# A DLRM tower on one core: two pieces of pairs a tile instead of four, table rests kept in PSUM, a last tile in quarters, and the next tile's rows selected between a tile's products and its sums

## The chip, the cores and the metric

One core of a Trainium2 chip. The metric is the device time of one execution in microseconds (us), lower is better; for the kernel before it is given as the median of three runs. The program's engines are PE (TensorE, matmul), DVE (VectorE), ACT (ScalarE), POOL (GpSimd) and SP (SyncE), each with its own in-order instruction stream, and DMA queues. They wait for each other through counting semaphores (`wait_ge`).

## The reference, cut to what matters

B = 2048 samples, F = 32 categorical fields, D = 16 numbers a table row, 16 dense features. In the kernel's field order, 6 fields have tables of 1000 rows, 5 of 1250, 4 looked up on chip of the 12500-row kind (the others stay in DRAM), and the rest have 12500 or 125000 rows.

```python
e = stack([tbl_f[ids[:, f]] for f in range(32)], axis=1)      # 2048 x 32 x 16
z = sum(e[:, row, :] * e[:, col, :], axis=2)                   # all 496 pairs of fields
h = concatenate([z, dense_ctx], axis=1)                        # 2048 x 512
h = maximum(h @ W_top1 + b_top1, 0)                            # 512 -> 512
h = maximum(h @ W_top2 + b_top2, 0)                            # 512 -> 256
y = h @ W_top3                                                 # 256 -> 1
```

## The kernel before, in words

The batch is cut into 16 tiles of 128 samples (samples on partitions); two tiles are a half (256 samples, 8 halves).

**Rows from DRAM.** 17 of the 32 fields are gathered by POOL with one indirect DMA each (L273), so 17 a tile and 272 in all, in the order of the tiles, into `emb`, a ring of SLOTS = 4 tiles. POOL may go to tile t once the products of tile t-4 are done (L270).

**Rows from tables on chip.** The other 15 fields (the three kinds of LOOK_UP, L694: 1000, 1250 and 12500 rows) are looked up by matmul. The row number is split into a block number and a place within the block. SP broadcasts the block numbers of a half to all partitions (`wide`, L221); ACT makes one-hots from them, in an Abs (`distance`, L285) and a Relu (`one_hot`, L293), two tiles at a time; the first half's one-hots and the small kinds' of the second come from DVE (L467). The last kind (12500 rows) has 10 blocks, the two small kinds 2 each. The float32 tables are split once, at the start, into three bf16 parts: ACT casts the high part (L363), DVE subtracts it in place from the table in SBUF (L449), ACT casts the middle part (L357), DVE subtracts again and writes the low part (L458). PE multiplies one-hots with parts into `rows_ps` (`look_up`, L571, 186 matmuls a tile), and DVE picks the right place within the block: `select` multiplies by a mask (L479) and sums (L488), in four groups, one a PSUM bank, into `emb`. Semaphore `masked` tells PE that a bank is free for the next tile's look-up, `looked_up` tells DVE that it is full.

**Pairs.** ACT's `spread(t)` (L304 to L312) waits for the gathered and the selected rows of tile t, copies the 32 rows to PSUM (`emb_ps`, two buffers) and repeats half of them behind the tile in `emb`. DVE's `pairs(t)` (L529) multiplies the PSUM copy with the tile shifted by 1 to 16 fields, in four pieces of up to four shifts (2048 products each, L509, L514), into three buffers `prod`, and sums over D (L524) into `z`. The order is multiply 0, multiply 1, reduce 0, multiply 2, reduce 1, multiply 3, reduce 2, reduce 3. DVE runs `select(t + 1)` and then `pairs(t)`; for tile 0 `select(1)` lies inside `pairs(0)`.

**Layers.** PE's loop for t = 0 to 15 (L671): transpose the sums of tile t-1 (L586; ACT copies them to `zT`, L320), look up tile t+2, then on even t the first layer of the half before (L642), on odd t its second layer (L653) and output (L664). ACT's loop (L378): `copy_sums(t-1)`, three steps of one-hots, `spread(t+1)`, then the remaining one-hots of the half t//2+2 mixed with the layers' Relu (L333, L341) and the copy of y (L347). One-hots are made in loops 0 to 11 only. SP issues `load_wide(half)` when the one-hots of the half two before are done, and then loads the dense features of tiles 2·half and 2·half+1, each of which waits until a tile's sums in the 4-slot `z` were transposed (L257); the next `load_wide` stands behind them in SP's order.

**The last tile.** Two of its four pieces aren't reduced on DVE but summed by PE (`summed`, L582: 16 matmuls with the identity, each run as two passes), the other two are reduced on DVE and transposed. PE does the layers of tiles 12 and 13, then those of tile 14 alone, and between them the pieces of tile 15; the first layer of tile 15 (L624) is accumulated piece by piece.

Of the kernel before, what the change touches and what calls it, by code (L numbers as in the profile page):

```python
# [6 lines left out]
P = 128  # L7
TILES = 2
SLOTS = 4
PIECES = 4  # L10
PROD_BUFFERS = 3

PLAIN = ((0, False), (1, False), (2, False), (3, False))
ALTERNATING = ((0, True), (1, False), (2, True), (3, False))
# [19 lines left out]
def dlrm_tower(nc, kinds, dense, ids, ids_by_half, looked_tables, gathered_tables, consts, w1, b1, w2, b2, w3,  # L34
# [15 lines left out]
    assert K1 == PIECES and K2 == 4 and K3 == 2 and PAIRS + ND == K1 * P and F * PIECES == P  # L50
# [5 lines left out]

    DISTANCES = [list(range(PIECES * k + 1, min(PIECES * k + 5, F // 2))) for k in range(PIECES)]

    PLANS = [PLAIN] * LAST_TILE + [ALTERNATING]


    GROUPS = []
    for n, k in enumerate(kinds):
        lot = 512 // (k.inner * D)
        lots = -(-k.fields // lot)
        lot = -(-k.fields // lots)
        GROUPS += [(n, f, min(f + lot, k.fields)) for f in range(0, k.fields, lot)]

    LATE = [g for g, (n, _, _) in enumerate(GROUPS) if n == LAST]
    EARLY = [g for g, (n, _, _) in enumerate(GROUPS) if n != LAST]  # L70


# [12 lines left out]

    def number_of(tile, at):

        return PIECES * tile + at

    def reduced_up_to(tile, at):  # L90

        return sum(not on_pe for t in range(tile) for _, on_pe in PLANS[t]) + sum(
            not on_pe for _, on_pe in PLANS[tile][:at + 1])

    with ExitStack() as ctx:
# [15 lines left out]
        z = sb("z", [P, SLOTS, K1 * P])  # L111
        prod = sb("prod", [P, PROD_BUFFERS, P * D])
# [12 lines left out]
        rows_in = sb("rows_in", [HALVES * LOOKED, HALF], I32)  # L125
        scaled_rows = sb("scaled_rows", [HALVES * LOOKED, HALF])
        numbers = sb("numbers", [HALVES * LOOKED, HALF], F16)
# [3 lines left out]
        parts = [sb(f"parts_{k.name}", [P, k.fields * k.outer, 3, k.inner * D], BF16) for k in kinds]  # L131
        mask = [sb(f"mask_{k.name}", [P, B // P, k.fields, k.inner], BF16) for k in kinds]
        picked = [sb(f"picked{g}", [P, (end - f) * D, kinds[n].inner]) for g, (n, f, end) in enumerate(GROUPS)]
# [7 lines left out]
        prod_flat = prod[:, :, :].rearrange("p b c -> p (b c)")  # L141
        zT_flat = zT[:, :, :, :].rearrange("p b c n -> p (b c n)")
        raw_small = [held[:, :, :].rearrange("p m n -> p (m n)") for held in (h1, w2_sb)]

        def raw_of(n, lot):
            k = kinds[n]
            width = k.inner * D
            held, first = (raw_small[n], 0) if n < LAST else (prod_flat, 0)
            if n == LAST and lot.stop * width > PROD_BUFFERS * P * D:
                held, first = zT_flat, lot.start  # L150
            return held[0:k.rows, (lot.start - first) * width:(lot.stop - first) * width].rearrange(
                "p (a c) -> p a c", c=width)

        tables = []
        for n, k in enumerate(kinds):
            lot = k.fields if k.outer * k.inner < P // 2 else 1
            tables += [(n, slice(f * k.outer, (f + lot) * k.outer)) for f in range(0, k.fields, lot)]

        emb_ps = [psum(f"emb_ps{i}", [P, F * D]) for i in range(2)]
        mlp_ps = [psum(f"mlp_ps{i}", [P, 2 * HALF]) for i in range(2)]  # L160
        rows_ps = [psum(f"rows_ps{g}", [P, 512]) for g in range(len(GROUPS))]

        zT_ps = mlp_ps[0][:, :].rearrange("p (c n) -> p c n", n=P)
        y_ps = mlp_ps[1][:, HALF:HALF + TILES]
# [64 lines left out]
        def _(sp):  # L229
# [14 lines left out]
            for tile in range(SLOTS):  # L244
                load_dense(sp, tile)
# [520 lines left out]
```

## Time and profile before

| | us |
|---|---|
| median of 3 runs (lowest, highest) | 411.83 (410.06, 412.24) |
| the profiled execution's own time | 412.14 |
| span of that execution in the trace | 410.3 |
| DVE busy | 354.8 (86%) |
| PE busy (matmul) | 317.1 (77%) |
| POOL busy | 271.9 (66%) |
| ACT busy | 265.5 (65%) |
| mean granted TensorE clock | 0.892 of full |

A busy time is the sum over the whole span; a timeline row gives start, duration, engine, line, operation, output and inputs, the count of merged instructions, and in brackets how long the engine had been idle before it and what ended that. Times are from the start of the span. Consecutive instructions of an engine overlap a little, so the cost of one in a queue is read from start to start.

### The profile page before, as it was taken

How to read it: one execution, taken by the hardware profiler on the slowest of the kernel's cores; microseconds unless marked ns; L12 is line 12 of the kernel's file. 1: busy time of each engine (PE TensorE's matmuls, PEld its weight loads, DVE VectorE, ACT ScalarE, POOL GpSimd, SP SyncE). 2: the span in 40 equal slices, each digit the busy share in tenths (PEclk: the TensorE clock that was granted, in tenths of full speed). 3: DMA queues.
4: the chain of work that ended last, by engine and by line, in shares of the span. 5: the costliest groups of instructions: out<-in, count | busy, mean ns of one | idle time of the engine just before them, and what ended most of it. 6: DMA issues, size and time to landing. Idle time of an engine off the chain costs nothing.

```text
span 410.3 us, 8535 instructions
## 1 busy us (share of the span) xinstructions
PE 317.1 (77%) x3598; PEld 296.8 (72%) x3598; DVE 354.8 (86%) x312; ACT 265.5 (65%) x280; POOL 271.9 (66%) x276
## 2 busy tenths in 40 slices
PE   0229920991999699969996999697969996758996
PEld 0229920991989598959896989697968995546996
DVE  4798994089999999999999999999999999999040
ACT  2464809999699859986998699859993021121112
POOL 5789777777777777777777777777777777600000
PEclk9999975797799979997999799979996999575999
DMA  7877100110311030113011300130101100100000
GB/s 185 260 204 252 10 7 7 9 10 6 105 7 11 6 105 8 10 9 105 6 11 7 106 8 10 7 106 6 11 6 10 8 8 6 8 0 0 2 1 1
DMA packets 17519, 16.89 MB, mean 41 GB/s; under 512 B 9964, under 2 KB 15196, under 8 KB 17482
## 3 DMA queue, kind: packets, MB, share of 16 engines
q1 hardware_dynamic: 8499, 14.04, 11.2%
q0 software_dynamic: 8704, 2.25, 7.1%
q8 instruction: 28, 0.46, 0.5%
q10 hardware_dynamic: 279, 0.07, 0.1%
q14 instruction: 9, 0.07, 0.1%
HBM read 16.27 MB, written 0.07 MB: 40 GB/s over the span
## 4 chain that ended last, share of the span: by engine, by line
DVE 60%; issue 12%; POOL 11%; PE 11%; ACT 3%; DMA 1%; DVEq 0%; ACTq 0%
DVE prod L509 28%; DVE z L524 22%; POOL emb L273 11%; DVE emb L488 5%; DVE picked L479 5%; PE rows_ps L571 3%; PE mlp_ps L653 3%; PE emb_ps L582 2%; PE mlp_ps L582 2%; ACT hot L293 1%; DVE prod L514 1%; PE mlp_ps L642 1%; ACT hot L285 1%; PE rows_ps L624 1%; DMA emb<-table,ids_all 1%
## 5 line engine op out<-in xcount | busy, mean ns | idle before, releaser
L273 POOL DMA_INDIRECT emb<-table,ids_all x255 | 240.8, 944 | 77.7 <-issue 77.7
L571 PE MATMUL rows_ps<-parts,hot 125*128 125x160 bf16 (+2 forms) x2976 | 188.6, 232 | 46.0 <-ACT hot L293 19.0
L571 PEld LDWEIGHTS rows_ps<-parts,hot 125*128 125x128 bf16 x2976 | 186.4, 106 | 47.2 <-ACT hot L293 19.3
L509 DVE TENSOR_TENSOR prod<-emb_ps,emb 128x2048 f32<-128x2048 f32 x64 | 135.9, 2144 | 12.2 <-PE emb_ps L582 12.2
L524 DVE TENSOR_REDUCE z<-prod 128x128 f32<-128x2048 f32 (+1 forms) x62 | 135.4, 2204 | 0.0
L285 ACT ACTIVATE hot<-wide,const 125x1024 bf16<-125x1024 f16 (+2 forms) x94 | 111.5, 1222 | 19.5 <-DMA wide<-numbers_dram 19.5
L293 ACT ACTIVATE hot<-hot,const 125x2048 bf16<-125x2048 bf16 (+2 forms) x59 | 103.7, 1779 | 0.1
L642 PE MATMUL mlp_ps<-zT,w_sb 128*128 128x256 f32 (+1 forms) x256 | 60.0, 392 | 7.4 <-ACT h L333 6.8
L642 PEld LDWEIGHTS mlp_ps<-zT,w_sb 128*128 128x128 f32 x256 | 48.5, 203 | 16.7 <-ACT h L333 9.2
L479 DVE TENSOR_TENSOR picked<-rows_ps,mask 128x384 f32<-128x384 f32 (+1 forms) x64 | 29.4, 516 | 17.8 <-PE rows_ps L571 17.7
L273 POOL DMA_INDIRECT emb<-table,ids_first x17 | 30.8, 1813 | 7.2 <-issue 4.9
L653 PE MATMUL mlp_ps<-h,w_sb 128*128 128x256 f32 (+1 forms) x144 | 32.6, 384 | 1.3 <-ACT zT L320 0.8
L311 ACT COPY emb_ps<-emb 128x512 f32<-128x512 f32 x16 | 9.3, 584 | 32.8 <-DMA emb<-table,ids_all 27.8
L653 PEld LDWEIGHTS mlp_ps<-h,w_sb 128*128 128x128 f32 x144 | 26.6, 205 | 5.3 <-issue 1.1
L488 DVE TENSOR_REDUCE emb<-picked 128x96 f32<-128x384 f32 (+1 forms) x64 | 28.8, 510 | 0.0
L586 PE MATMUL mlp_ps<-ident,z 128*128 128x128 f32 x61 | 12.9, 347 | 18.3 <-issue 18.1
L333 ACT ACTIVATE h<-mlp_ps,b_sb 128x256 f32<-128x256 f32 (+1 forms) x32 | 14.3, 449 | 18.8 <-PE mlp_ps L642 18.8
L664 PEld LDWEIGHTS mlp_ps<-w_sb,h 128*128 128x128 f32 x64 | 10.0, 236 | 21.1 <-issue 17.7
L664 PE MATMUL mlp_ps<-w_sb,h 128*128 128x1 f32 x64 | 10.6, 284 | 18.1 <-ACT h L341 18.1
L586 PEld LDWEIGHTS mlp_ps<-ident,z 128*128 128x128 f32 x61 | 8.7, 178 | 21.1 <-issue 20.8
L341 ACT ACTIVATE h<-mlp_ps,b_sb 128x256 f32<-128x256 f32 (+1 forms) x18 | 7.5, 447 | 15.1 <-PE mlp_ps L653 15.1
L320 ACT COPY zT<-mlp_ps 128x512 f32<-128x512 f32 x15 | 8.6, 574 | 9.4 <-PE mlp_ps L586 9.4
(42 smaller groups left out, 101.2 us busy)
## 6 DMA issues: line engine op xcount, KB each, us to landing
wide<-numbers_dram SPq DMA_DIRECT2D x8, 960.0 KB
emb<-table,ids_all POOLq DMA_INDIRECT x255, 2.3
prod<-tables SPq DMA_DIRECT2D x3, 700.0 KB
w_sb<-w SPq DMA_DIRECT2D x1, 1024.0 KB, 5.3
zT<-tables SPq DMA_DIRECT2D x1, 700.0 KB
w_sb<-w SPq DMA_DIRECT2D x1, 512.0 KB, 6.3
w_sb<-tables SPq DMA_DIRECT2D x1, 350.0 KB
h<-tables SPq DMA_DIRECT2D x1, 336.0 KB
```

The costliest lines, as they stand in the source:

```text
L273: nc.gpsimd.indirect_dma_start(emb[:, s, f * D:(f + 1) * D], None, gathered_tables[f - LOOKED], bass.IndirectOffsetOnAxis(ap=at, axis=0)). ...
L285: nc.scalar.activation(hot_of(n, half % 2, a), wide_of(n, half % 2), ACT.Abs, bias=const[0:k.rows, k.number + a:k.number + a + 1]).then_in ...
L293: nc.scalar.activation(blocks, blocks, ACT.Relu, bias=const[0:k.rows, 0:1], scale=-1.0).then_inc(hot_made[n], lot.stop - lot.start)
L479: nc.vector.tensor_tensor(picked[g][:, :, :].rearrange("p (f d) a -> p f d a", d=D), rows_ps[g][:, 0:(end - f) * D * k.inner].rearrange("p ...
L488: nc.vector.reduce_sum(emb[:, s, (first + f) * D:(first + end) * D], picked[g][:, :, :], AX_X).then_inc(selected, 1)
L509: last = nc.vector.tensor_tensor(o[:, 0:count * F * D].rearrange("p (r x) -> p r x", r=count), here[:, :].unsqueeze(1).to_broadcast([P, co ...
L524: nc.vector.reduce_sum(z[:, s, piece * P:piece * P + count], prod[:, number % PROD_BUFFERS, 0:count * D].rearrange("p (q d) -> p q d", d=D ...
L571: last = nc.tensor.matmul(rows_ps[g][:, (f - first) * k.inner * D:(f - first + 1) * k.inner * D], hot[n][0:k.rows, half % 2, a, f * HALF + ...
L586: return nc.tensor.matmul(out_ps, z[:, tile % SLOTS, c * P:(c + 1) * P], ident[:, :], start=True, stop=True, is_transpose=True)
L642: last = nc.tensor.matmul(mlp_ps[m % 2][:, cols], w1_sb[:, c, m * P:(m + 1) * P], zT[:, tile // 2 % 2, c, cols], start=(c == 0), stop=(c = ...
L653: last = nc.tensor.matmul(mlp_ps[m % 2][:, cols], w2_sb[:, c, m * P:(m + 1) * P], h1[:, c, cols], start=(c == 0), stop=(c == K2 - 1))
L664: last = nc.tensor.matmul(y_ps[:, t:t + 1], h2[:, c, cols.start + t * P:cols.start + (t + 1) * P], w3_sb[:, c:c + 1], start=(c == 0), stop ...
```

## The change: what it does

- PIECES is 2: a tile's products are made in two instructions of 8 and 7 shifts (and the small one for shift 16) into one buffer of four quarters, and summed in two. All products of tile t stand ahead of `select(t + 1)`, and that ahead of the sums of tile t. The first product of a tile waits until all sums of the tile before are done.
- `select` handles the 12500-row kind in one mask product and one sum over two banks (six instructions a tile instead of eight).
- `emb` has 3 slots, `z` has 2; dense features are loaded later in SP's order, after `load_wide(half)` those of tiles 2·half-4 and 2·half-3.
- Tables are split in ten units (one for each small kind, two a field of the large one); the rest after the high part is written to PSUM by DVE, and the middle and low parts are made from there.
- The first half's one-hots of the large kind are made in two instalments, one a tile; DVE also makes 6 of the 10 blocks of the second half, ahead of `select(0)`, and ACT only the other 4.
- The last tile runs in quarters: quarter 0 is summed by PE, quarters 1 to 3 are reduced on DVE. The second layer of tiles 12 and 13 moves up into loop 14, and PE's sum of quarter 0 to before the first layer of tile 14.

```diff
-SLOTS = 4
-PIECES = 4
-PROD_BUFFERS = 3
+SLOTS = 3
+SUM_SLOTS = 2
+PIECES = 2
+QUARTERS = 4
+EARLY_BLOCKS = 6
...
+            def rest(u):
+                dve.wait_ge(high_made, u + 1)
+                if u >= 2:
+                    dve.wait_ge(low_made, u - 1)
+                nc.vector.tensor_tensor(split_ps(u), unit_of(raw[units[u][1]], u), part_of(u, 0),
+                                        ALU.subtract).then_inc(rest_made, 1)
+            def low(u):
+                dve.wait_ge(middle_made, u + 1)
+                nc.vector.tensor_tensor(part_of(u, 2), split_ps(u), part_of(u, 1), ALU.subtract).then_inc(low_made, 1)
             def split_tables():
+                for u in range(len(units)):
+                    rest(u)
+                    if u:
+                        low(u - 1)
+                    if u == KINDS - 1:
+                        first_one_hots(0, range(LAST))
+                    if u == KINDS + 1:
+                        first_tile_hots(0)
+                low(len(units) - 1)
+                first_tile_hots(1)
...
             def pairs(tile):
                 dve.wait_ge(emb_ready, 2 * (tile + 1))
+                if tile:
+                    dve.wait_ge(reduced, PIECES * tile)
+                for piece in range(PIECES):
+                    multiply(tile, PIECE[piece], 2 * piece)
+                if tile < LAST_TILE:
+                    select(tile + 1)
+                if tile >= SUM_SLOTS:
+                    dve.wait_ge(transposed, tile - SUM_SLOTS + 1)
+                for piece in range(PIECES):
+                    dve.wait_ge(multiplied, PIECES * tile + piece + 1)
+                    reduce(tile, 2 * piece, 2)
+            def last_pairs():
+                tile, before = LAST_TILE, PIECES * LAST_TILE
+                dve.wait_ge(emb_ready, 2 * (tile + 1))
+                dve.wait_ge(reduced, before)
+                multiply(tile, QUARTER[0], 0)
+                multiply(tile, QUARTER[1], 1)
+                multiply(tile, QUARTER[2], 2)
+                dve.wait_ge(transposed, tile - SUM_SLOTS + 1)
+                dve.wait_ge(multiplied, before + 2)
+                reduce(tile, 1, 1)
+                multiply(tile, QUARTER[3], 3)
+                for q in (2, 3):
+                    dve.wait_ge(multiplied, before + q + 1)
+                    reduce(tile, q, 1)
...
             split_tables()
-            dve.wait_ge(low_made, len(tables))
+            first_one_hots(1, [LAST], EARLY_BLOCKS)
             select(0)
             first_one_hots(1, range(LAST))
-            for tile in range(LAST_TILE + 1):
-                if 0 < tile < LAST_TILE:
-                    select(tile + 1)
+            for tile in range(LAST_TILE):
                 pairs(tile)
+            last_pairs()
...
-            hot_steps(1, 0, 2)
+            for i in ONE[0:2]:
+                hot_steps(1, i, i + 1)
             spread(0)
-            hot_steps(1, 2, 8)
+            for i in ONE[2:]:
+                hot_steps(1, i, i + 1)
             spread(1)
-            hot_steps(1, 8, ONE)
...
                 if t >= 2 and t % 2 == 0:
                     first_layer(t // 2 - 1)
+                    if t == LAST_TILE - 1:
+                        second_layer(t // 2 - 1, t)
+                        output(t // 2 - 1)
...
+            end_transpose(0)
             first_layer(len(TURNS) - 2)
-            end_transpose(0)
-            second_layer(len(TURNS) - 2)
+            second_layer(len(TURNS) - 2, LAST_TILE)
             output(len(TURNS) - 2)
-            for at in range(1, PIECES):
-                end_transpose(at)
-                end_first_layer(at - 1)
-            end_first_layer(PIECES - 1)
+            end_first_layer(0)
+            for q in range(1, QUARTERS):
+                end_transpose(q)
+                end_first_layer(q)
```

## Rows read from the trace of the kernel before

**Rows 1.** Page, part 1: busy us, share of the span, instructions of each engine

```profile
PE 317.1 (77%) x3598; PEld 296.8 (72%) x3598; DVE 354.8 (86%) x312; ACT 265.5 (65%) x280; POOL 271.9 (66%) x276
```

**Rows 2.** Page, part 4: the chain that ended last, shares by engine

```profile
DVE 60%; issue 12%; POOL 11%; PE 11%; ACT 3%; DMA 1%; DVEq 0%; ACTq 0%
```

**Rows 3.** DVE's timeline over one tile; start, us, engine, line, operation, count

```profile
126.47 4.47 DVE L509 TENSOR_TENSOR prod<-emb_ps,emb 128x2048 f32<-128x2048 f32 x2
130.87 2.27 DVE L524 TENSOR_REDUCE z<-prod 128x128 f32<-128x2048 f32 x1
...
137.45 1.74 DVE L509 TENSOR_TENSOR prod<-emb_ps,emb 128x1536 f32<-128x1536 f32 x1
...
139.45 4.20 DVE L524 TENSOR_REDUCE z<-prod 128x128 f32<-128x2048 f32 x2
143.57 1.82 DVE L479 TENSOR_TENSOR picked<-rows_ps,mask 128x384 f32<-128x384 f32 x4
145.31 1.80 DVE L488 TENSOR_REDUCE emb<-picked 128x96 f32<-128x384 f32 x4
147.03 4.47 DVE L509 TENSOR_TENSOR prod<-emb_ps,emb 128x2048 f32<-128x2048 f32 x2
```

**Rows 4.** POOL's gathers: by source line (ns min/median/max, first and last start), one of its timeline

```profile
L273 POOL DMA_INDIRECT emb<-table,ids_all x255: 940/944/1117, 38.8 to 356.1; - x128
L273 POOL DMA_INDIRECT emb<-table,ids_first x17: 942/1079/10806, 2.8 to 27.7; - x17
...
14.87 2.25 POOL L273 DMA_INDIRECT emb<-table,ids_first  x1 [0.30 <-issue]
```

**Rows 5.** DVE's timeline of the start, up to the first products

```profile
12.41 0.95 DVE L458 TENSOR_TENSOR parts<-h,parts 125x768 bf16<-125x768 f32 x1
14.48 1.82 DVE L449 TENSOR_TENSOR prod<-prod,parts 125x1600 f32<-125x1600 f32 x1 [1.11 <-ACT parts L363]
...
23.21 4.04 DVE L467 TENSOR_SCALAR hot<-wide,const 125x1024 bf16<-125x1024 f16 x10
...
35.85 1.82 DVE L458 TENSOR_TENSOR parts<-zT,parts 125x1600 bf16<-125x1600 f32 x1
...
42.56 2.22 DVE L467 TENSOR_SCALAR hot<-wide,const 125x1536 bf16<-125x1536 f16 x4
44.70 4.48 DVE L509 TENSOR_TENSOR prod<-emb_ps,emb 128x2048 f32<-128x2048 f32 x2
```

**Rows 6.** DVE's waits (us in total, times, longest), then PE's timeline, tile 2's look-up

```profile
DVE picked L479 <- PE rows_ps L571: 17.7, 3, 12.8
...
72.29 10.90 PE L571 MATMUL rows_ps<-parts,hot 125*128 125x160 bf16 x120 [18.02 <-ACT hot L293]
```

**Rows 7.** ACT's timeline: spread of tiles 1 and 15, last Relu of tiles 12 and 13

```profile
61.27 0.59 ACT L311 COPY emb_ps<-emb 128x512 f32<-128x512 f32 x1 [9.65 <-DMA emb<-table,ids_all]
...
358.50 0.59 ACT L311 COPY emb_ps<-emb 128x512 f32<-128x512 f32 x1 [7.48 <-DMA emb<-table,ids_all]
...
365.29 0.47 ACT L333 ACTIVATE h<-mlp_ps,b_sb 128x256 f32<-128x256 f32 x1 [1.93 <-PE mlp_ps L642]
```

**Rows 8.** PE's timeline over two tiles: the first look-up and the transposition that ends them

```profile
103.52 12.71 PE L571 MATMUL rows_ps<-parts,hot 125*128 125x64 bf16 x186
...
143.75 1.09 PE L586 MATMUL mlp_ps<-ident,z 128*128 128x128 f32 x4 [1.00 <-issue]
```

**Rows 9.** PE's timeline of the end

```profile
371.72 6.67 PE L653 MATMUL mlp_ps<-h,w_sb 128*128 128x256 f32 x16 [0.77 <-ACT zT L320]
...
379.93 3.82 PE L642 MATMUL mlp_ps<-zT,w_sb 128*128 128x128 f32 x32
383.58 7.15 PE L582 MATMUL emb_ps<-ident,prod 128*128 128x128 f32 x32
390.57 1.95 PE L653 MATMUL mlp_ps<-h,w_sb 128*128 128x128 f32 x16
...
402.53 1.95 PE L624 MATMUL rows_ps<-zT,w_sb 128*128 128x128 f32 x16
```

More of the change, by code:

```diff
@@ L137, in dlrm_tower @@
             "p (t f) -> p t f", f=LOOKED) for i in range(2)]
[L141 to L152, printed above, removed]
@@ new lines, in dlrm_tower @@
+        for n, k in enumerate(kinds):
+            field = k.outer * k.inner * D
+            lot = k.fields if n < LAST else 1
+            for f in range(0, k.fields, lot):
+                half = lot * field // (1 if n < LAST else 2)
+                units += [(len(tables), n, c, half // 2) for c in range(f * field, (f + lot) * field, half)]
+                tables.append((n, slice(f * field, (f + lot) * field)))
+        emb_ps = psum("emb_ps", [P, 2, F * D])
+        mlp_ps = psum("mlp_ps", [P, 2, 2 * HALF])
@@ new lines, in dlrm_tower @@
+        late_ps = psum("late_ps", [P, 2, 512])
+        rows_ps = [psum(f"rows_ps_{k.name}", [P, 512]) for k in kinds[:LAST]]
+        zT_ps = mlp_ps[:, 0, :].rearrange("p (c n) -> p c n", n=P)
+        y_ps = mlp_ps[:, 1, HALF:HALF + TILES]
+        end_zT_ps = [emb_ps[:, 0, 0:P], mlp_ps[:, 0, 0:P], mlp_ps[:, 1, 0:P], emb_ps[:, 1, 0:P]]
+        end_h1_ps = [rows_ps[0][:, 0:P], rows_ps[1][:, 0:P], late_ps[:, 0, 0:P], late_ps[:, 1, 0:P]]
+        assert LAST == 2 and kinds[LAST].fields % 2 == 0 and LAST_TILE % 2 == 1
@@ L217, in hot_of, with split_ps, unit_of, part_of @@
             return hot[n][0:kinds[n].rows, q, a, :]
+        def split_ps(u):
+            n, width = units[u][1], units[u][3]
+            return (emb_ps, mlp_ps)[u % 2][0:kinds[n].rows, :, 0:width]
+        def unit_of(held, u):
+            _, n, first, width = units[u]
+            return held[0:kinds[n].rows, first:first + 2 * width].rearrange("p (b c) -> p b c", b=2)
+        def part_of(u, part):
+            return unit_of(parts[units[u][1]][:, part, :], u)
+        def rows_of(n, f):
+            k = kinds[n]
+            width = k.inner * D
+            if n < LAST:
+                return rows_ps[n][:, f * width:(f + 1) * width]
+            return late_ps[:, f // (k.fields // 2), f % (k.fields // 2) * width:(f % (k.fields // 2) + 1) * width]
         def load_wide(sp, half):
@@ L254, in _ @@
                 load_wide(sp, half)
-                for tile in (2 * half, 2 * half + 1):
-                    sp.wait_ge(transposed, tile - SLOTS + 1)
+                for tile in range(max(2 * half - 4, SUM_SLOTS), 2 * half - 2):
                     load_dense(sp, tile)
+            for tile in range(2 * HALVES - 4, LAST_TILE + 1):
+                load_dense(sp, tile)
         @block.gpsimd
@@ L463, in first_one_hots @@
+            def first_one_hots(half, some, most=P):
                 dve.wait_ge(wide_loaded[half], 16)
@@ L465, in first_one_hots @@
                     k = kinds[n]
-                    for a in range(k.outer):
+                    for a in range(min(k.outer, most)):
                         nc.vector.tensor_scalar(hot_of(n, half, a), wide_of(n, half),
@@ L755 @@
             [np.asarray(inputs[f"tbl_{f}"]).reshape(k.rows, k.outer, k.inner, D).transpose(0, 1, 3, 2).reshape(
-                k.rows, k.outer, D * k.inner) for f in order[k.first:k.first + k.fields]], axis=1))
+                k.rows, -1) for f in order[k.first:k.first + k.fields]], axis=1))
         for k in kinds]
```

321 lines of the change are left out of this document (140 added, 181 removed).

## The prediction

> **What bounds the kernel now.** I read the busy times first: DVE is the fullest engine, but 14% of the span short of full, and POOL, with nothing but gathers, has 272 us [rows 1]. The chain of waits goes through DVE for 60% of the span, then "issue" and POOL, 23% together [rows 2]. So there are stages. The timelines give three.
>
> The start: DVE begins the first products at 44.70 [rows 5]. Then it stands still, 12.8 us in one wait, for the look-up of tile 2 [rows 6], which PE starts at 72.29 because the one-hots of the second half are late: ACT has them behind the spread of tile 1, and that waited until 61.27 for gathers [rows 7]. The middle: one tile follows the other on DVE in 147.03 - 126.47 = 20.56 us with nothing between [rows 3]. Counting back three tiles from 147.03, products of tile 1 began at 85.35; counting forward ten, those of tile 14 at 352.6, and those of tile 15, whose rows are selected already (20.56 less 3.46 of select, the step from 143.57 to 147.03), at 369.7. The end: 410.3 - 369.7 = 40.6 us, in which PE works through two layer turns and 2 x 7 us of summing [rows 9].
>
> Behind DVE runs a second line: POOL. Tiles 1 to 15 take 255 gathers from 38.8 to 356.1, 1.249 us each, 21.24 a tile [rows 4]. That is slower than DVE's 20.56. It doesn't show because DVE starts so late: tile 15 is gathered at 358.50 [rows 7] and wanted at 369.7. **Once the stall of the start goes, POOL is the next thing to be late.**
>
> **The change, part by part.**
>
> *The stall of tiles 1 and 2.* DVE makes 6 of 10 blocks of the second half's large one-hots early; ACT's other four come before it waits for tile 1's gathers. PE can look up tile 2 as soon as tile 1's mask products are through, about 57, and needs some 13 us at most: ready long before it is wanted at about 75. The stall goes, 85.35 - 44.70 - 20.56 = 20.1 us.
>
> *One tile on DVE.* A 2048-column product costs 4.40/2 = 2.20 start to start, an 1792-column reduction 4.12 - 2.19 = 1.93 [rows 3]; so 1.04 ns a column and about 0.07 an instruction. Columns stay; instructions fall by two products, two sums and two in select: 6 x 0.07 = 0.4. New is the wait of a tile's first product for the sum just in front of it on the same engine; rows overlap by 0.08 (4.47 against 4.40), which is lost, and a little more for the signal: +0.12. I take 20.3 a tile; bounds 20.1 and 20.6.
>
> *The start of DVE.* The rests and lows in 800 columns cost half of 1.82 less the overlap, plus 0.04, i.e. 0.91 each (0.95 unoverlapped for 768 [rows 5]). After the small one-hots, at about 18, come 8 rests and 9 lows, 15.5; the large one-hots of half 0 in two instalments of ten at half width, bounded by 0.20 and 0.40 each (half and all of 4.04/10 [rows 5]), I take 0.25, near half since they are bound by columns: 5.0; six early blocks 2.4; select 3.3; small one-hots 2.2. First products at 18.0 + 28.4, say 46.7, against 44.70: this is the price, 2 us, bounds 45 and 50. So DVE alone would be ready for tile 15 at 46.7 + 15 x 20.3 = 351.2.
>
> The output or input of those subtractions in PSUM is priced at nothing extra: a product that reads PSUM costs the same per column and per instruction as a sum that reads SBUF [rows 3]. The Trainium skill (VectorE: DVE Perf Modes, The TRN2 errata) gives a PSUM source 120 cycles of fixed cost against 58; by that DVE's start would be 1.3 us later, an estimate from the page, and POOL's line below hides it.
>
> *The gathers of the start.* Tile 0's 17 gathers start at 2.8, and with 1.249 each tile 1's would start at 24.0; they start at 38.8 [rows 4]: 14.8 lost. The rows show how. The gather of 14.87 ends at 17.12, which is 0.82 after the subtraction that began at 14.48 [rows 5]; the last of tile 0, begun at 27.7 and 10.81 long, ends at 38.5, again 0.82 after the last of an unbroken row of subtractions (35.85 + 1.82 = 37.67). So a gather that begins under a subtraction of two SBUF operands waits for its end, and in a row of them gets no turn. The Trainium skill (SBUF — State Buffer, Who interferes with whom) has DVE instructions with two SBUF inputs contend with GpSimd's reads, but infers that making DMA descriptors isn't held up; by the second half the rests would cost nothing and DVE's line would rule. This trace speaks against the second half: 9.9 us on one gather.
>
> With the change a low reads PSUM and SBUF, so every second instruction lets POOL in. Rest and low take 1.82. After a rest ends, the gather ends 0.82 later and the next begins 0.30 after that, at 1.12: inside the next rest (0.91 to 1.82). So each is held again and a gather takes 1.82 instead of 1.25, +0.57, over the 15.5 us of rests and lows: 8.5 gathers, 4.9 us. The one-hots: gathers under them took about 0.3 longer (the median of tile 0's is 1.08, not 0.94 [rows 4]); DVE has 14 us of them, about 8 gathers, 2.3. What was lost ahead of the tenth gather stays: it began at 14.87, and would at 2.8 + 9 x 1.249 = 14.04 [rows 4], 0.8. Sum 8.0 instead of 14.8, +0.2 in either for the small one-hots at 42. So everything that POOL does comes 6.8 earlier; bounds: no blocking by rests, 11.7; as before, 0. Three slots instead of four cost nothing: a tile's gathers begin at least 3 us after the products three tiles back. Tile 15 is complete at 358.5 - 6.8 = 351.7, its products begin 1.0 later (spread: two copies, 0.98): **352.7**. DVE's 351.2 lies just below. The lines cross near tile 13. I take 353.0.
>
> *PE and ACT.* Select between products and sums shifts PE: the look-up of t+2 may start 10.2 into tile t (products 8.5, masks 1.7) and is wanted 28.8 into it. PE's path over two tiles, from look-up to freed, is 143.75 + 0.9 - 103.52 less 1.0 idle = 40.1 [rows 8], against 2 x 20.3 = 40.6. It just fits. ACT has stalls of its own removed: `load_wide` no longer stands behind a dense load that waits for tile 2·half-3. In ACT's order the spread of t+1 comes at the earliest 11.9 into tile t and at the latest (my count through its list: 7.0 of one-hots, four Relu paced by PE, 10.3, two Relu, 2.5) at about 15 of 20.3. Cost nothing; if that cover fails it is the rival below.
>
> *The end.* Tile 15's spread at 351.9. ACT has the Relu of tiles 12 and 13 behind it, as before: 365.76 - 358.50 = 7.3 [rows 7] -> 359.2. Second layer and output 379.93 - 371.72 = 8.2 -> 367.4; full clock would take up to 3.3 off (half of 6.67 [rows 9]). Transposition 0.6, summing of quarter 0 7.0, first layer of tile 14 3.7 and Relu 0.4 -> 379.1. Second layer 1.95, Relu and output 1.1 -> 382.1. Quarter 0 0.95, then three rounds of transposition, copy and eight matmuls, 1.7 each, the last eight starting at 387.2. In the trace they start 1.0 into the last row of [rows 9], 403.5, and 6.8 later all is over: 394.0. One sum of 7 us leaves PE, but the layers of tiles 12 and 13 take its place: the end is 41.0 long against 40.6. Gain nearly nothing. With part of the clock back I take 393.8.
>
> **Sum.** 369.7 -> 353.0 is 16.7; end +0.2: 16.5. Against the profiled execution's own 412.14 (span + 1.84) 395.6. That execution lies 0.3 above the median of 411.83, so 395.3 to 395.6; I give 395.6.
>
> **Rivals.**
> *A. DVE's line rules* (rests don't hold gathers, or cheap one-hots): tile 15 at 351.2 or with a lighter start 349.5, and ACT's Relu earlier: 392 to 394. For it: the page's rule above, and early gathers barely touched under short subtractions; against: two ends at exactly +0.82. 15%.
> *B. Gathers lose as much as before* (PSUM-output subtractions and lows hold them too, or tile-width one-hots do): POOL's line stays, products of tile 15 at 359.5, end 400.3: 402. For it: nothing shows a subtraction with one PSUM operand beside a gather except the products, whose gathers are 0.944. 15%.
> *C. Look-ups become the bound, slower.* PE pauses between transposition and freed banks in the middle of a tile, and its clock stays low: the look-up at 72.29, after 18 us idle, took 10.9 for 120 [rows 6], so 16.9 for 186, not 12.71. If one in two ran so, PE's two tiles are 40.1 + 4.2 = 44.3, tile 15 begins at about 67 + 7 x 44.3 = 377, the end is 418, 420 as measured. It turns slower than before when two tiles exceed (369.7 - 67)/7 = 43.2, so from 3 us on. Against: PE has 0.5 us to idle in two tiles, less than now, and rows after full tiles show no such length. 5%.
> *D. Half of it:* ACT or PE slip 0.3 to 0.8 a tile: 398 to 404. 12%.
> Forecast (POOL's line with resonance, DVE close below) 53%.
>
> **Numbers.** Within 0.5% (about 2 us, what a measurement here can tell) of no change: 2%. Slower: 4%. Faster: 94%, since A, B, D and the forecast all end there. The range takes in A and B: 392 to 403.
>
> **What would show it.** Tile 1's first gather near 31; gathers of about 1.5 long in the split; no wait of `select` near 66 to 83; first products at 46 to 48; DVE's step 20.3 early, 21.24 late, with the spread waiting for DMA; products of tile 15 at 353; end about 41 behind. Wrong if the step exceeds 21.3, if DVE waits for `rows_ps`, or if gathers start at 38 or later.

## The result and the profile after

| us | before | after | predicted |
|---|---|---|---|
| median of 4 runs (lowest to highest) | 410.94 (409.13 to 412.24) | 389.36 (388.98 to 390.25) | 395.6 (392 to 403) |
| ratio, 95% interval | | 0.948 (0.944 to 0.953) | 0.960 |
| span of the profiled execution | 410.3 | 387.4 | 393.8 |
| first products (tile 0) | 44.70 | 48.98 | 46.7 |
| first gather of tile 1 | 38.79 | 25.92 | near 31 |
| spread of tile 15 | 358.50 | 347.95 | 351.9 |
| products of tile 15 | 369.7 | 354.68 | 353.0 |
| end, behind the spread of tile 15 | 51.8 | 39.45 | 41.9 |

Faster, as forecast with a chance of 94%, but 6.2 us more than forecast, and 2.6 below the low end of the range. Two words used below: a *rest* is the subtraction that leaves a table less its high part, a *low* the one that makes the low part. Busy times and the chain's shares by engine, after (against [rows 1, 2]):

```profile
PE 303.9 (78%) x3567; PEld 286.0 (74%) x3567; DVE 357.5 (92%) x245; ACT 255.1 (66%) x279; POOL 261.4 (67%) x276
...
POOL 67%; issue 22%; PE 8%; ACT 1%; DMA 1%; POOLq 0%
```

DVE is fuller than it was, yet no longer in the chain: 89% of that is POOL's gathers and "issue", nearly all of it the 0.30 us between them. DVE's timeline after, at the start and over one tile (against [rows 3, 5]):

```profile
21.30 1.00 DVE L459 TENSOR_TENSOR emb_ps<-prod,parts 125x800 f32<-125x800 f32 x1 [0.76 <-ACT parts L356]
...
27.07 0.98 DVE L464 TENSOR_TENSOR parts<-emb_ps,parts 125x800 bf16<-125x800 f32 x1
...
30.80 1.00 DVE L459 TENSOR_TENSOR mlp_ps<-prod,parts 125x800 f32<-125x800 f32 x1
...
35.44 1.00 DVE L459 TENSOR_TENSOR mlp_ps<-prod,parts 125x800 f32<-125x800 f32 x1
...
38.24 3.13 DVE L484 TENSOR_SCALAR hot<-wide,const 125x512 bf16<-125x512 f16 x10
41.29 2.46 DVE L492 TENSOR_SCALAR hot<-wide,const 125x1024 bf16<-125x1024 f16 x6
...
130.50 8.22 DVE L526 TENSOR_TENSOR prod<-emb_ps,emb 128x4096 f32<-128x4096 f32 x2
...
140.65 1.75 DVE L515 TENSOR_REDUCE emb<-picked 128x96 f32<-128x384 f32 x3
142.31 8.47 DVE L539 TENSOR_REDUCE z<-prod 128x256 f32<-128x4096 f32 x2
150.88 8.22 DVE L526 TENSOR_TENSOR prod<-emb_ps,emb 128x4096 f32<-128x4096 f32 x2
```

A tile takes 150.88 - 130.50 = 20.38, and no select waits for a look-up any more; 48.98 + 15 x 20.38 gives the 354.7 at which tile 15's products begin, so DVE runs without a stop from the first products on: every step is 20.38, and DVE never waited for a gather. The gathers by source line, then some of them (against [rows 4]):

```profile
L274 POOL DMA_INDIRECT emb<-table,ids_all x255: 940/945/1696, 25.9 to 345.5; - x128
L274 POOL DMA_INDIRECT emb<-table,ids_first x17: 941/947/1608, 2.7 to 24.7; - x17
...
22.02 1.09 POOL L274 DMA_INDIRECT emb<-table,ids_first  x1 [0.30 <-issue]
...
27.17 0.94 POOL L274 DMA_INDIRECT emb<-table,ids_all  x1 [0.30 <-issue]
...
30.91 1.69 POOL L274 DMA_INDIRECT emb<-table,ids_all  x1 [0.30 <-issue]
...
35.56 1.70 POOL L274 DMA_INDIRECT emb<-table,ids_all  x1 [0.30 <-issue]
...
38.80 0.94 POOL L274 DMA_INDIRECT emb<-table,ids_all  x1 [0.30 <-issue]
...
42.58 1.28 POOL L274 DMA_INDIRECT emb<-table,ids_all  x1 [0.30 <-issue]
```

The 10.81 is gone. Read this beside DVE's rows: a gather begun under a rest (SBUF in, PSUM out) ends 0.80 to 0.82 after the rest does: 22.30 -> 23.11, 31.80 -> 32.60, 36.44 -> 37.26. One begun under a low that reads PSUM (27.17) runs free, and so does one beside ten one-hots of 512 columns (38.80). Beside those of 1024 the gather of 42.58 loses 0.34; it ends 0.12 behind the last of them (43.74). ACT's and PE's timelines of the end (L333 is the Relu of the first layer, L674 the first layer, L685 the second, L618 the sum of quarter 0):

```profile
347.95 0.59 ACT L312 COPY emb_ps<-emb 128x512 f32<-128x512 f32 x1 [8.00 <-DMA emb<-table,ids_all]
348.79 0.83 ACT L333 ACTIVATE h<-mlp_ps,b_sb 128x256 f32<-128x256 f32 x2
...
354.75 0.47 ACT L333 ACTIVATE h<-mlp_ps,b_sb 128x256 f32<-128x256 f32 x1 [1.67 <-PE mlp_ps L674]
```

```profile
349.30 5.41 PE L674 MATMUL mlp_ps<-zT,w_sb 128*128 128x256 f32 x16 [4.09 <-ACT h L333]
355.27 3.72 PE L685 MATMUL mlp_ps<-h,w_sb 128*128 128x256 f32 x16 [0.56 <-ACT h L333]
...
361.01 7.15 PE L618 MATMUL emb_ps<-ident,prod 128*128 128x128 f32 x32
```

ACT stands 8.00 us before the spread of tile 15, waiting for the last gather, with the Relu of tiles 12 and 13 queued behind it; PE waits 4.09 for that Relu. The sum of quarter 0 starts at 361.01, though its product, begun at 354.68, had been there since about 356.9. So the end hangs on the last gather **through ACT's order**, and DVE's line has some 4 us of slack. Experiment 1 tests it.

### The profile page after: what moved, and what is told of

Its sections match the earlier page's. It is cut to its first block, busy times and chain, and to the rows that moved or that the text cites. A ratio compares the mean times of both kernels' runs of the same rounds, so it can differ in the third digit from the quotient of the medians.

```text
span 387.4 us, 8377 instructions
## 1 busy us (share of the span) xinstructions
PE 303.9 (78%) x3567; PEld 286.0 (74%) x3567; DVE 357.5 (92%) x245; ACT 255.1 (66%) x279; POOL 261.4 (67%) x276
## 4 chain that ended last, share of the span: by engine, by line
POOL 67%; issue 22%; PE 8%; ACT 1%; DMA 1%; POOLq 0%
POOL emb L274 67%; PE mlp_ps L674 2%; PE mlp_ps L685 2%; PE emb_ps L618 2%; PE rows_ps L656 1%; DMA emb<-table,ids_all 1%; ACT h L333 1%; PE mlp_ps L696 1%; DMA ids_first<-ids 0%; PE late_ps L656 0%; ACT h L341 0%; POOLq L75 0%; ACT zT L325 0%; PE mlp_ps L622 0%; ACT emb L313 0%
## 5 line engine op out<-in xcount | busy, mean ns | idle before, releaser
L607 PE MATMUL late_ps<-parts,hot 125*128 125x160 bf16 x1920 | 143.5, 239 | 7.8 <-DVE hot L484 4.5
L607 PEld LDWEIGHTS late_ps<-parts,hot 125*128 125x128 bf16 x1920 | 140.6, 101 | 8.4 <-DVE hot L484 4.7
L539 DVE TENSOR_REDUCE z<-prod 128x256 f32<-128x4096 f32 (+3 forms) x33 | 133.5, 4084 | 0.0
L526 DVE TENSOR_TENSOR prod<-emb_ps,emb 128x4096 f32<-128x4096 f32 (+3 forms) x34 | 131.7, 3916 | 1.6
L607 PE MATMUL rows_ps<-parts,hot 125*128 125x64 bf16 (+1 forms) x1056 | 50.4, 224 | 49.4 <-DVE picked L506 31.7
L607 PEld LDWEIGHTS rows_ps<-parts,hot 125*128 125x128 bf16 x1056 | 48.5, 116 | 51.9 <-issue 34.1
L674 PE MATMUL mlp_ps<-zT,w_sb 128*128 128x256 f32 (+1 forms) x256 | 57.0, 383 | 4.8 <-ACT h L333 4.1
L674 PEld LDWEIGHTS mlp_ps<-zT,w_sb 128*128 128x128 f32 x256 | 47.9, 199 | 11.7 <-ACT h L333 4.5
L333 ACT ACTIVATE h<-mlp_ps,b_sb 128x256 f32<-128x256 f32 (+1 forms) x32 | 14.6, 458 | 40.0 <-PE mlp_ps L674 40.0
L685 PE MATMUL mlp_ps<-h,w_sb 128*128 128x256 f32 (+1 forms) x144 | 29.8, 360 | 1.6 <-ACT h L333 1.6
L685 PEld LDWEIGHTS mlp_ps<-h,w_sb 128*128 128x128 f32 x144 | 24.5, 190 | 4.9 <-ACT h L333 2.4
L515 DVE TENSOR_REDUCE emb<-picked 128x96 f32<-128x384 f32 (+2 forms) x48 | 27.9, 635 | 0.0
L274 POOL DMA_INDIRECT emb<-table,ids_first x17 | 18.1, 1062 | 7.1 <-issue 4.9
L506 DVE TENSOR_TENSOR picked<-rows_ps,mask 128x384 f32<-128x384 f32 (+1 forms) x32 | 16.4, 554 | 0.0
L506 DVE TENSOR_TENSOR picked<-late_ps,mask 128x640 f32<-128x640 f32 x16 | 13.0, 812 | 0.0
```

Of the source, the lines that this page charges most:

```text
L274: nc.gpsimd.indirect_dma_start(emb[:, s, f * D:(f + 1) * D], None, gathered_tables[f - LOOKED], bass.IndirectOffsetOnAxis(ap=at, axis=0)). ...
L333: nc.scalar.activation(h1[:, m, cols], source, ACT.Relu, bias=b1_sb[:, m:m + 1]).then_inc(h1_relu, 1)
L506: nc.vector.tensor_tensor(picked[n][:, :, :].rearrange("p (b f d) a -> p b f d a", b=banks, d=D), held[:, :, 0:fields * D * k.inner].rearr ...
L515: nc.vector.reduce_sum(emb[:, s, k.first * D:(k.first + k.fields) * D], picked[n][:, :, :], AX_X).then_inc(selected, 1)
L526: last = nc.vector.tensor_tensor(o[:, 0:count * F * D].rearrange("p (r x) -> p r x", r=count), here.unsqueeze(1).to_broadcast([P, count, F ...
L539: nc.vector.reduce_sum(z[:, s, first:end], prod_flat[:, first * D:end * D].rearrange("p (q d) -> p q d", d=D), AX_X).then_inc(reduced, 1)
```

## The experiments

Each was timed over three rounds beside the kernel before, which took 410.6 to 411.6 in them. "Products of tile 15" and the like are starts in the profiled execution.

**1. Does ACT's order set the end?** In the changed kernel, tile 15's spread goes behind the four Relu of tiles 12 and 13:

```diff
-                if 0 < t < LAST_TILE:
+                if 0 < t < LAST_TILE - 1:
                     spread(t + 1)
...
                     if t == LAST_TILE - 1:
+                        spread(t + 1)
                         layers_end(t // 2 - 1)
```

> The changed kernel with one move in ScalarE's loop 14: the spread of tile 15, which waits for the last gather until 347.95, stands behind the four Relu of tiles 12 and 13 instead of ahead of them. Theory (the end hangs on the last gather only because the Relu and with them PE's layers queue behind that wait): PE's first layer of tiles 12 and 13 is through before 348, the second layer before 354, and the end starts from the products of tile 15 (354.7) and the sums of tile 14 instead: 5 to 6 us off the span, 381 to 383. Rival (the vector engine's own line, products of tile 15 at 354.7 and the reductions behind them, sets the end): no change, 387 +-0.5.

Measured 385.43 (ratio to before 0.938, 0.936 to 0.941), span 384.2. ACT's timeline, then PE's:

```profile
347.88 0.47 ACT L333 ACTIVATE h<-mlp_ps,b_sb 128x256 f32<-128x256 f32 x1 [1.25 <-PE mlp_ps L675]
348.25 0.59 ACT L312 COPY emb_ps<-emb 128x512 f32<-128x512 f32 x1
```

```profile
357.68 7.22 PE L619 MATMUL emb_ps<-ident,prod 128*128 128x128 f32 x32 [1.74 <-DVE prod L527]
```

The spread waits for no gather, and the end comes 3.2 earlier: the theory's kind, less than its 5 to 6. PE now waits 1.74 for DVE's product, and DVE's line lay 0.65 later in this execution (products of tile 15 at 355.33): the next line is DVE's, right behind. In all kernels with this order the end is 28.5 to 28.9 behind the products of tile 15 (here 384.2 - 355.33); in the changed kernel and its variants without it, 39.5 to 40.8 behind the spread of tile 15.

**2. Are the early one-hots what removed the stall?** `EARLY_BLOCKS = 6` becomes 0 in the changed kernel.

> The changed kernel with EARLY_BLOCKS = 0: ScalarE makes all ten blocks of the second half, all of them ahead of the spread of tile 1. Theory (the stall went because the one-hots now stand ahead of the wait for tile 1's gathers, not because the vector engine makes six of them; and the end hangs on the gathers): first products 2.4 us earlier, about 46.6; spread of tile 1 at 65 to 67; the look-up of tile 2 is ready within 1 us of being wanted; last gather as now, end 387 +-1. Rival (the early blocks are what removes the stall): select of tile 2 waits 5 us or more, the products of tile 15 come later than 358, end 391 or more.

Measured 388.33 (0.944, 0.939 to 0.948), span 387.9. First products 1.8 earlier (47.20), products of tile 15 also (352.89), and no wait for a look-up came back: the early blocks aren't needed in the changed kernel. The end didn't follow DVE, since the spread (347.54) stayed. The four runs lie between 385.73 and 389.66, so whether this is faster than the changed kernel's 389.36 isn't told.

**3. Experiments 1 and 2 together.**

> e1 and e2 together: spread of tile 15 behind the Relu, no early blocks on the vector engine. Theory (with the order in ScalarE mended, the vector engine's first products, 47.2 in e2 against 49.7 in e1, carry through to the end): products of tile 15 at 352.5 to 353.5, span 381.5 to 382.5. Rival (the last gather at 348 or PE's own line bounds): span 384 or more.

Measured 383.15 (0.931, 0.929 to 0.934), span 381.7: with ACT's order mended DVE's earlier line carries through, 353.25 + 28.5.

**4. Only the order, on the kernel before.** All one-hots of the second half ahead of the wait for tile 1's gathers:

```diff
-            hot_steps(1, 2, 8)
+            hot_steps(1, 2, ONE)
             spread(1)
-            hot_steps(1, 8, ONE)
```

> The kernel before with one move: ScalarE makes all one-hots of the second half's large kind ahead of the spread of tile 1 instead of six steps of them behind it. Theory (the order of the wait is the whole stall): look-up of tile 2 ends at about 72 instead of 83, products of tile 1 at 74 to 75 instead of 85.4, tile 15's at 359 to 360 where its gathers (358.5) just allow it, end 10 to 11 us earlier, span 399 to 401. Rival (the gathers of the start already bound, or PE's slow clock does): less than 5 us gained.

Measured 404.43 (0.985, 0.982 to 0.988), span 402.3. Products of tile 1 come at 74.76, not 85.36, and 10.6 us of start have become 8.0 of end: tile 15's spread stays at 358.69 and the end is 43.6 behind it. The second line takes over, as [rows 4, 7] had it: gathers are 67% of the chain now. The wait of 12.8 has become 2.0; the one behind it, 3.66, is still there, so the order is the larger part of the stall and not all of it.

**5. Narrow subtractions?** Experiment 4 with the tables split in units of 800 columns, results in place in SBUF.

> The kernel before with the one-hots ahead of the spread of tile 1 (as in e4) and the large tables split in units of 800 columns instead of 1600, still in place in SBUF. Theory (smaller subtractions that wait for ScalarE between them let the gathers in, whatever memory the rests lie in): no gather longer than 2.5 us, tile 1's first gather at 26 to 29 instead of 38.9, tile 15's spread at 349 to 352 instead of 358.7, span 396 to 399 against 402.3 of e4. Rival (two SBUF operands hold the gathers at any width): one gather of 8 us or more, spread of tile 15 above 356, span 401 to 403.

Measured 404.18 (0.982, 0.979 to 0.985), span 402.4. POOL's and DVE's timelines:

```profile
25.60 12.12 POOL L284 DMA_INDIRECT emb<-table,ids_first  x1 [0.30 <-issue]
```

```profile
35.02 0.98 DVE L459 TENSOR_TENSOR zT<-zT,parts 125x800 f32<-125x800 f32 x1
35.92 2.00 DVE L468 TENSOR_TENSOR parts<-zT,parts 125x800 bf16<-125x800 f32 x2
```

The theory failed: narrow subtractions don't free POOL. The gather, begun 0.51 into a subtraction of 25.09, ends at 37.72, 0.82 behind the end of the first of the last two lows (35.92 + 0.98 = 36.90). In this row each subtraction starts 0.08 ahead of the end of the one before it; the last low starts at 36.92, and this pause of 0.02 is the first in the row. In the kernel before, too, the gather of 10.81 was let in at the row's first pause, 0.03 long (37.67 to 37.70). Another gather here, begun at 22.83 beside ten one-hots of 1024 columns, took 2.47.

**6. PSUM for the rests?** In the changed kernel `split_ps(u)` returns `unit_of(raw[units[u][1]], u)`, in place in SBUF.

> The changed kernel with the rests kept in place in SBUF, so that both subtractions of the split have two SBUF operands, as before; units of 800 columns and all else as changed. Theory (subtractions of two SBUF operands hold the gathers): tile 1's first gather at 30 to 38 instead of 25.9, tile 15's spread later than 347.95 by the same amount, and the end later by that: 391 to 398. Rival (the gathers are earlier for another reason, such as the order of the loads or the smaller units): first gather of tile 1 at 26 to 27, end 387 +-1.

Measured 390.42 (0.949, 0.946 to 0.953), span 391.5. The first gather of tile 1 starts at 26.98, the longest gather is 2.19, and the spread of tile 15 comes at 350.70, 2.75 later (in the longest of four executions, 388.68 to 393.32). So rests with both operands and result in SBUF don't bring the 10.8 back; the theory failed. DVE's timeline, then POOL's:

```profile
18.45 0.98 DVE L458 TENSOR_TENSOR prod<-prod,parts 125x800 f32<-125x800 f32 x1
19.35 0.98 DVE L463 TENSOR_TENSOR parts<-prod,parts 125x800 bf16<-125x800 f32 x1
21.12 0.99 DVE L458 TENSOR_TENSOR prod<-prod,parts 125x800 f32<-125x800 f32 x1 [0.78 <-ACT parts L355]
```

```profile
18.96 2.19 POOL L273 DMA_INDIRECT emb<-table,ids_first  x1 [0.30 <-issue]
```

This gather, begun 0.51 into the rest, wasn't let in at that rest's end, where the low followed without a pause, but at the low's (20.34 + 0.81 = 21.15), which DVE's wait for ACT follows. It looks like the shutting out of experiment 5, cut short by a wait. First products 49.20, no earlier than 48.98, and a rest and its low start 0.90 apart in both kernels: PSUM cost DVE nothing. The Trainium skill's higher fixed cost of a PSUM source (VectorE: DVE Perf Modes, The TRN2 errata), by which they would have come earlier, isn't seen here.

**7. Whole width and SBUF.** Experiment 6 with `half = lot * field`, 1600 columns.

> e3 (the changed kernel, rests in place in SBUF) with units of a whole field, 1600 columns, as before the change. Theory (the width of the subtractions is what holds the gathers): one gather of 5 us or more again, tile 1's first gather at 33 to 39 instead of 27.0, tile 15's spread later by as much, 356 to 360, span 396 to 401. Rival (something else moved the gathers): tile 1's first gather below 29, span 390 to 393.

Measured 392.09 (0.953, 0.951 to 0.956), span 390.7; longest gather 2.12. The theory failed here as well: width, place and result of the subtractions are as in the kernel before, and no gather is held for long. What is left is one thing that all variants of the changed kernel share: waits inside DVE's row.

**8. A wait as a pause, on the kernel before.** Ahead of a rest, a wait for the low directly in front of it on DVE, so that the two can't overlap.

```diff
                     if i < len(tables):
                         n, lot = tables[i]
                         dve.wait_ge(high_made, i + 1)
+                        if i >= 2:
+                            dve.wait_ge(low_made, i - 1)
```

> The kernel before with one wait more: before each first subtraction from the third on, the vector engine waits for its own low part of two units earlier, the instruction just in front of it (the changed kernel has this wait because the PSUM pair is used again). Theory (an unbroken row of subtractions of two SBUF operands holds a gather to its end, and any pause lets it in): no gather above 3 us, tile 1's first gather at 29 to 32 instead of 38.8, tile 15's spread at 349 to 352; the end unchanged within 1 us (410 span), since the stall at tile 2 still sets the vector engine's line. Rival (something else in the start holds the gather): one gather of 8 us or more, spread of tile 15 at 358 +-1.

Measured 405.29 (0.985, 0.981 to 0.990), span 402.6. DVE's timeline, then POOL's:

```profile
26.24 1.82 DVE L460 TENSOR_TENSOR parts<-prod,parts 125x1600 bf16<-125x1600 f32 x1
28.16 1.82 DVE L451 TENSOR_TENSOR prod<-prod,parts 125x1600 f32<-125x1600 f32 x1
29.91 1.82 DVE L460 TENSOR_TENSOR parts<-prod,parts 125x1600 bf16<-125x1600 f32 x1
...
71.83 0.49 DVE L481 TENSOR_TENSOR picked<-rows_ps,mask 128x320 f32<-128x320 f32 x1 [6.09 <-PE rows_ps L573]
```

```profile
26.75 2.13 POOL L273 DMA_INDIRECT emb<-table,ids_first  x1 [0.30 <-issue]
29.18 1.62 POOL L273 DMA_INDIRECT emb<-table,ids_all  x1 [0.30 <-issue]
```

The first subtraction ends at 28.06, the next starts at 28.16: a pause of 0.10, where [rows 5] has overlaps of 0.08. The gather, begun 0.51 into its subtraction like the one in the kernel before, ends at 28.88, +0.82, not 10.81 later. Tile 1's first gather comes at 29.2, not 38.8. The end moved too, against the expectation: the stall of tile 2 hung on the spread of tile 1 in ACT's order [rows 7], and that on these gathers, so it shrank from 12.8 to 6.09 and products of tile 1 begin at 78.11.

**9. Pause and order, both on the kernel before.**

> e4 (one-hots ahead of the spread of tile 1) and the wait of e9 together on the kernel before. Theory: spread of tile 15 at 349 to 352 instead of 358.7, products of tile 15 as in e4 at 361.2, and PE, whose layers of tiles 12 and 13 are then done before the sums of tile 14, starts its end 4 to 5 us earlier: span 397 to 399 against 402.3 of e4. Rival (the last gather doesn't bound e4): span 402 +-0.7.

Measured 399.07 (0.970, 0.966 to 0.975), span 396.5; products of tile 1 at 74.94, spread of tile 15 at 352.28, products of tile 15 at 359.25. So the last gather did bound experiment 4. PE's timeline, the second layer of tiles 12 and 13:

```profile
360.84 3.69 PE L654 MATMUL mlp_ps<-h,w_sb 128*128 128x256 f32 x16 [0.77 <-ACT zT L320]
```

**10. Experiment 6 without the changed kernel's own wait of this kind** (`if u >= 2: dve.wait_ge(low_made, u - 1)`).

> e3 (the changed kernel with rests in place in SBUF) without the vector engine's wait for its own low part, which the in-place form does not need. Theory (the pause that this wait makes is what lets the gathers in): one gather of 4 us or more, tile 1's first gather at 30 to 37 instead of 27.0, span 394 to 400. Rival: gathers and span as in e3, 27.0 and 391.5 +-1.

Measured 390.19 (0.949, 0.944 to 0.953), span 387.9, longest gather 1.71, spread of tile 15 at 348.43. The theory failed: that wait isn't what frees POOL in the changed order; waits for ACT of 0.78 to 0.81, one for each large table, are there without it. And with the rests in SBUF, the spread is only 0.5 later than with them in PSUM. Of the 2.27 between it and experiment 6, 1.82 are there at tile 1's first gather (25.16 against 26.98), and the gather of 2.19 accounts for 1.25 of these: much of experiment 6's 2.75 was the moment at which one gather met a subtraction. The medians of the two, 390.42 and 390.19, don't differ.

**11. Is select between products and sums worth anything?** Experiment 1 with select ahead of a tile's products:

```diff
+                if 0 < tile < LAST_TILE:
+                    select(tile + 1)
...
-                if tile < LAST_TILE:
+                if tile == 0:
                     select(tile + 1)
```

> e1 (spread of tile 15 behind the Relu, where the vector engine's line sets the end) with select(t + 1) ahead of the products of tile t for tiles 1 to 14, as before the change. Theory (where select lies is worth nothing once the look-ups are in time): step of a tile 20.4, span within 1.5 us of e1's 384.2. Rival (select between products and sums is what gives the look-ups their time): waits of select for rows_ps or late_ps of over 3 us in all, span 387 or more.

Measured 382.32 (0.929, 0.927 to 0.932), span 382.0. DVE's timeline:

```profile
73.75 8.21 DVE L527 TENSOR_TENSOR prod<-emb_ps,emb 128x4096 f32<-128x4096 f32 x2
...
90.60 1.02 DVE L507 TENSOR_TENSOR picked<-rows_ps,mask 128x384 f32<-128x384 f32 x2
...
93.94 8.21 DVE L527 TENSOR_TENSOR prod<-emb_ps,emb 128x4096 f32<-128x4096 f32 x2
```

The theory (worth nothing) missed: 20.19 a tile instead of 20.38, and no look-up late. This part of the change loses 0.19 a tile. In the changed kernel the first product starts 0.10 behind the end of the sum just ahead of it (142.31 + 8.47 = 150.78, then 150.88), where other neighbours on DVE overlap by 0.08; with select between them that pause is gone.

**12. The best of them**: experiment 3 and select ahead from tile 2 on.

> A version for speed: spread of tile 15 behind the Relu (e1), no early blocks (e2), and select(t + 1) ahead of the products from tile 2 on (e6), inside for tiles 0 and 1. Theory (the step is 20.19 with select ahead, because it covers the wait of the first product for the sum in front of it, against 20.38; start as in e7): products of tile 15 at 351 to 352.5, span 380 to 381.5, with one stall of up to 2 us in select at tile 3. Rival (PE's or the gathers' line has taken over): span 382 or more.

Measured **380.12 (0.924, 0.920 to 0.929)**, span 378.2, 9 us under the changed kernel. DVE's and PE's timelines:

```profile
349.70 6.69 DVE L527 TENSOR_TENSOR prod<-emb_ps,emb 128x2048 f32<-128x2048 f32 x3
```

```profile
352.05 7.23 PE L621 MATMUL emb_ps<-ident,prod 128*128 128x128 f32 x32 [1.74 <-DVE prod L527]
```

PE waits for DVE's last products, which begin 28.5 before the end: here DVE is the bound from 46.49 on, without a stop.

## Why the prediction was right and wrong

**Right.** The stall of tiles 1 and 2 goes (experiment 4 shows the order as the cause of its larger wait, experiment 2 that the early one-hots aren't needed). A tile takes 20.38 on DVE, 20.3 forecast. The end hangs on the last gather. A gather under a subtraction of two SBUF operands ends 0.82 behind it. PE's two tiles fit: no look-up late, so rivals C and D didn't come; nor B.

**Wrong, 6.4 us of span (393.8 against 387.4), in two terms and one path.**

*"So each is held again and a gather takes 1.82 instead of 1.25, +0.57": 8.5 gathers, 4.9 us; one-hots 2.3.* The spread of tile 15 came 3.95 earlier than forecast. The term supposes a rest every 1.82 without a gap, each meeting a gather. I left out that DVE waits for ACT's high parts: in DVE's waits after, the rests wait 5.6 us in six waits, 0.76 to 0.79 for each of the four large tables. That these waits break the beat is my reading of the rows; no run tries it by itself. What the rows give is each gather's time less 0.944: from the tenth gather on, the stretch for which 4.9 stood, those begun under a rest lost 2.0, and only two of them over 0.6. And the one-hots of 512 columns hold nothing; those for which 2.3 stood cost 0.6. The two terms were 2.9 and 1.7 too large. Against them, 1.5 were lost ahead of the tenth gather where I had 0.8, and the small one-hots before the products cost 0.3, not 0.2; with a first gather 0.1 earlier that gives the 3.95. The same omission made the first products late, 48.98 for 46.7: 3.0 us of waits and pauses, 0.7 from the later start (18.67 for 18.0) and 1.1 from one-hots at 0.31, less 2.0 for two instructions that I counted too many and 0.5 of smaller terms and rounding. That cost nothing, since DVE had slack.

*"Second layer and output 8.2 ...; full clock would take up to 3.3 off".* From the spread of tile 15 to the sum of quarter 0 I had 16.1; it took 13.06, and the rest 26.4 where I had 26.0. The Relu part is as forecast (355.22 - 347.95 = 7.3). The second layer took 3.72, not 6.67 [rows 9]: the price that I gave it was that of the kernel before. I named that gain and counted 0.2 of it: "with part of the clock back". The granted clock, after, then before, in windows of start:end, length, busy time of PE, PEld, DVE, ACT, POOL, clock, DMA:

```profile
349.00:355.00 6.00, 5.41 (x16) 4.13 (x16) 5.90 (x3) 1.34 (x4) 0.00 (x0) 0.72 0.00 0
355.00:361.00 6.00, 5.07 (x28) 4.34 (x29) 6.00 (x3) 1.33 (x4) 0.00 (x0) 1.00 0.00 0
```

```profile
367.00:372.00 5.00, 1.37 (x5) 1.03 (x6) 5.00 (x4) 0.59 (x1) 0.00 (x0) 0.55 0.00 0
371.72:378.39 6.67, 6.67 (x16) 5.04 (x16) 6.67 (x4) 0.47 (x1) 0.00 (x0) 0.55 0.00 0
```

After, PE comes from 5.41 us of first layer with 0.56 idle between, and is at its upper level, 2.4 GHz. Before, it had been busy for 1.37 of 5 us, and stood mostly at the lower one, 1.2 GHz, during the layer. Moving the layer up isn't needed for that: in experiment 9, where the first layer ends about 2 us ahead of it, it took 3.69.

*The path: "The lines cross near tile 13", "DVE's step 20.3 early, 21.24 late, with the spread waiting for DMA".* They didn't cross: the step is 20.38 to the last tile, and the spread of tile 15 is done 5.8 us before its products start at 354.68. The end paragraph counts from the spread, through ACT's Relu, and that is the path that the run shows. But the sum is written from the products of tile 15 (353.0), and rival A lets DVE's line of 351.2 rule as soon as gathers are hardly held, 392 to 394. Gathers were hardly held, DVE's products came 1.7 later than forecast, and the end came 6.4 earlier all the same. With my own 41.9 behind a spread at 347.95 the span is 389.9, 391.7 as measured: already under the range. The products matter only once ACT's order is changed (experiments 1, 3, 12).

*A slip in an estimate.* The 1.3 us that the prediction works out from the Trainium skill (VectorE: DVE Perf Modes, The TRN2 errata) is the dearer fixed cost for twenty subtractions. Only the ten lows read PSUM, so the page's costs give half, 0.65 us, an estimate. No such cost is seen (experiment 6), and the sum didn't use it.

**Where the 22.9 us of span came from.** Order and pause alone, on the kernel before, give 410.3 - 396.5 = 13.8 (experiment 9; one by one 8.0 and 7.7, not quite additive). Of the other 9.1, 4.3 are there at the spread of tile 15 (352.28 against 347.95), on which the end hangs in both, and 4.7 come behind it. The clock has no part in these 4.7, since the second layer of tiles 12 and 13 took 3.69 in experiment 9 too, and the sums 7 us in both. 0.7 of them come between the spread and the end of those tiles' output, 4.0 behind that, where the changed kernel has one sum of 7 us less and three rounds of quarters in its place. Neither the quarters nor the split in smaller units was tried by itself.

**Open.** Why one gather is shut out at a subtraction's end and another isn't. In the 14 traces 123 gathers begin under a subtraction of two SBUF operands, and four went past its end: those of 10.81, 10.80, 12.12 and 2.19 us (kernel before, experiments 4, 5, 6). All four began 0.51 us behind that subtraction's start, all four met an end without a pause, and each was let in at the first end with one (0.03, 0.03, 0.02 and 0.78 us). At the same 0.51 but with a pause of 0.10, the gather of 26.75 in experiment 8 was let in at once. That speaks for the pause. But two begun at 0.50 and 0.52 were let in without one (19.64 in experiment 10, 20.98 in experiment 7), and so were those begun elsewhere in a subtraction, as that of 29.18 in experiment 8, 1.02 into the one of 28.16, whose successor started at 29.91. So the moment counts as well, and no run moved a gather's start alone. How much of the changed kernel's freedom is due to waits and how much to the moment isn't shown.

## What to carry to other kernels

Where an engine works in order, ask of each wait on a transfer what is queued behind it: twice here (one-hots behind tile 1's spread, Relu behind tile 15's) moving a line or two ahead of such a wait was worth 8.0 and 3.2 us of span. When a stall goes, count every engine's line to its last item, and hang the end on the one that its chain names, not on the fullest engine. Before counting on a beat between two engines, count the waits inside it.

## What the runs showed of the hardware

- Of 123 gathers begun under a DVE subtraction of two SBUF operands, 108 end 0.80 to 0.83 us behind it, at 800 and 1600 columns, result in SBUF or PSUM. Two that began within the first 0.04 us of one ran free (0.95 and 0.94 us). Beside one-hots of 1024 columns and more it is another figure: 46 slowed gathers end 0.12 us behind the end of such a one-hot; gathers begun beside those of 512 columns took 0.94 to 0.95, unless wider ones followed.
- In a row without pauses one gather took 10.81, 10.80 and 12.12 us (kernel before, experiments 4 and 5); a wait that makes a pause of 0.10 us in the row brought it to 2.13 and was worth 6.3 us of 411. The Trainium skill (SBUF — State Buffer, Who interferes with whom) has subtractions of this kind contend with GpSimd's reads, and infers that the making of DMA descriptors isn't held up by them. In these runs the gather as a whole is held; whether it is its reads or its descriptors that wait, no run tells.
- A wait on the instruction directly ahead on the same engine costs DVE 0.19 us a tile (20.38 against 20.19).
- 800-column subtractions start 0.90 apart whether they read PSUM or work in SBUF: the rests back in SBUF left the first products at 49.20 (48.98).
- The same 16 matmuls took 6.67 at a granted clock of 0.55 and 3.72 at 1.00.
